# A scan stage with its results in PSUM, its norms applied on ScalarE, written-out orders and three rings of banks

**Profile.** The page is one execution under the profiler, slowest core; times in us unless marked ns, Lnnn a source line. Parts: engine busy times, 40 slices in busy tenths (PEclk is TensorE's granted clock), DMA queues, the critical chain, the costliest instruction groups (busy, mean ns, idle before and its releaser), DMA issues. The chain is left out here.

```text
span 668.7 us, 14755 instructions
## 1 busy us (share of the span) xinstructions
PE 518.1 (77%) x5262; PEld 353.7 (53%) x5262; DVE 493.8 (74%) x1397; ACT 341.6 (51%) x468; POOL 276.0 (41%) x292
## 2 busy tenths in 40 slices
PE   1588778787978887859988998859797777798960
PEld 0455446455645554625577984224443453597850
DVE  6688885877596988977278985779787547398965
ACT  1136564475656765357367872232616344387850
POOL 6006402901380002877336764113515165066760
PEclk9779998899899998779899999796969576999995
DMA  7999700000041000011467663100000001676826
GB/s 259 337 335 334 231 2 1 1 2 2 1 136 43 2 1 2 9 44 53 115 185 240 180 211 114 37 0 5 28 1 32 2 31 40 192 212 189 262 70 189
DMA packets 59502, 69.09 MB, mean 103 GB/s; under 512 B 7373, under 2 KB 46790, under 8 KB 59174
## 3 DMA queue, kind: packets, MB, share of 16 engines
q1 hardware_dynamic: 54886, 58.76, 29.1%
q0 software_dynamic: 4544, 9.38, 4.1%
HBM read 37.23 MB, written 30.88 MB: 102 GB/s over the span
## 5 line engine op out<-in xcount | busy, mean ns | idle before, releaser
L743 POOL DMA_INDIRECT y_dram<-arena,goes_to x78 | 93.5, 1199 | 72.7 <-DVE goes_to L1809 69.6
L788 ACT ACTIVATE probs<-ps 128x768 f32<-128x768 f32 (+1 forms) x96 | 82.6, 883 | 66.4 <-PE ps L1084 66.2
L1549 DVE TENSOR_REDUCE row_maxima<-ps 128x2 f32<-128x256 f32 (+3 forms) x128 | 98.3, 816 | 24.4 <-PE ps L1059 23.9
L601 POOL TENSOR_TENSOR rstd<-var_eps,minus_half 128x4 f32<-128x4 f32 x16 | 17.0, 1064 | 183.4 <-DVE var_eps L1486 183.4
L735 POOL DMA_INDIRECT rows_dram<-probs,idx x64 | 67.8, 1060 | 48.2 <-DVE idx L1749 30.6
L920 ACT ACTIVATE arena<-ps,up_back 128x512 f32<-128x512 f32 x78 | 53.5, 686 | 38.8 <-PE ps L1310 38.6
L1324 PE MATMUL ps<-w,probs 128*128 x312 | 59.9, 273 | 11.9 <-issue 6.9
L1310 PE MATMUL ps<-arena 128*128 128x128 f16 x936 | 65.0, 219 | 1.8 <-DMA arena<-weights_dram 1.5
L1310 PEld LDWEIGHTS ps<-arena 128*128 128x128 f16 x936 | 58.6, 97 | 12.0 <-DMA arena<-weights_dram 2.2
L1815 DVE SCALAR_TENSOR_TENSOR probs<-arena,hid_scale,probs 128x512 f16<-128x512 f32 x78 | 58.6, 751 | 4.5 <-ACT probs L925 4.4
L925 ACT ACTIVATE probs<-arena,hid_scale 128x512 f16<-128x512 f32 x78 | 56.3, 722 | 2.5
(11 more groups left out here) (247 smaller groups left out, 1163.8 us busy)
## 6 DMA issues: line engine op xcount, KB each, us to landing
arena<-weights_dram SPq DMA_DIRECT2D x78, 256.0 KB
rows_dram<-grids SPq DMA_DIRECT2D x2, 8840.0 KB, 43.8
qk_sb<-rows_dram SPq DMA_DIRECT2D x78, 65.0 KB
arena<-in_w SPq DMA_DIRECT2D x2, 2304.0 KB
arena<-y_dram SPq DMA_DIRECT2D x32, 128.0 KB, 2.9
weights_dram<-w SPq DMA_DIRECT2D x2, 1152.0 KB, 6.7
y_dram<-arena,goes_to POOLq DMA_INDIRECT x78
x_all<-in_x SPq DMA_DIRECT2D x4, 256.0 KB, 8.2
```

The lines of the kernel that those rows point to most:

```text
L743: nc.gpsimd.indirect_dma_start(y_dram.ap(), bass.IndirectOffsetOnAxis(ap=goes_to[:, n % YT:n % YT + 1], axis=0), y_t[:, n % YT, :], None). ...
L788: nc.scalar.activation(probs[:, n % 2, :, PROB_AT[u]:PROB_AT[u] + size], ps[:, of:of + 2, 0:size], ACT.Exp).then_inc(slot_free[slot_of(("T ...
L1549: ins = nc.vector.tensor_reduce(row_maxima[:, t, 2 * p:2 * p + 2], ps[:, of:of + 2, o:o + keys], AX.X, ALU.max)
```

**Starting point.**

| | us |
|---|---|
| median of 3 runs (669.21 to 672.91) | 672.85 |
| the profiled execution, its own time | 670.51 |
| its span | 668.7 |
| TensorE busy | 518.1 |
| VectorE busy | 493.8 |
| ScalarE busy | 341.6 |
| GpSimd busy | 276.0 |

**Task.**

```python
def _L0_attn_b_ref(x, A, Bm, Cm, Dv, W_dt, conv_w, W_in, W_out):
    residual = x
    proj = jnp.einsum('bld,ed->ble', x, W_in)
    x_conv, x_ssm = jnp.split(proj, 2, axis=-1)
    # x_conv: depthwise convolution of 3 steps along l
    ...
    dt = jax.lax.stop_gradient(jnp.mean(x_ssm, axis=-1))
    dtv = dt[..., None] * W_dt[:, 0]
    a = jnp.einsum('ble,en->bln', dtv, A)
    u = jnp.einsum('ble,en->bln', dtv * x_ssm, Bm)
    # m_seq: m = a_t * m + u_t along l
    ...
    y = jnp.einsum('bln,ne->ble', m_seq, Cm) + Dv * x_ssm
    gate = jax.nn.sigmoid(y)
    z = x_conv * gate + y * (1.0 - gate)
    return jnp.einsum('ble,de->bld', z, W_out) + residual

def _L0_ffn_ref(x, Wg, bg, bias, W1, b1, W2, b2, Ws1, bs1, Ws2, bs2):
    scores = jax.nn.sigmoid(xf @ Wg.T + bg + bias)
    top_scores, top_idx = jax.lax.top_k(scores, TOP_K)   # 2 of 8 experts
    # weights: top_scores at top_idx
    ...
    h = jax.nn.gelu(jnp.einsum('td,ehd->teh', xf, W1) + b1, approximate=False)
    eo = jnp.einsum('teh,edh->ted', h, W2) + b2
    combined = jnp.einsum('ted,te->td', eo, weights)
    shared = jax.nn.gelu(xf @ Ws1.T + bs1, approximate=False) @ Ws2.T + bs2
    return (shared + combined).reshape(b, s, d)

x = x + _L0_attn_a_ref(_layernorm(x), ...)
x = x + _L0_ffn_ref(_layernorm(x), ...)
x = x + _L0_attn_b_ref(_layernorm(x), ...)
x = x + _L0_ffn_ref(_layernorm(x), ...)
```

**Modification.** The loop of the scan stage is replaced by lists written out for each engine. The projection of the direct term is scaled by Dv in its weights (`win_dv`) and adds up with the state's product in one PSUM bank, so that `y` is read from PSUM by ScalarE's sigmoid and VectorE's two operations. The norms of the stage are applied by ScalarE, as scale times x plus shift, with the shift made by GpSimd. GpSimd combines the tile results of batches 2 and 3. ScalarE writes the high half of the tokens from PSUM. `z` has two buffers, the normed tokens four. In the stage the banks form three rings: two banks for y, three for the convolution's projection and the shared expert's up, three for the rest. Fillers are put ahead of TensorE's waits in the stage. The diff, cut:

```diff
+RINGS = {"all": (7, 1, 3, 5, 6, 2, 4, 0), "y": (0, 1), "wide": (2, 3, 4), "rest": (5, 6, 7)}
+def ring_of(unit):
+    if unit[0] == "y":
+        return "y"
+    if unit[0] == "xc" or unit[0] == "su" and unit[1] == 1:
+        return "wide"
+    if unit[0] in ("sx", "dt", "mo") or unit[0] in ("gx", "gg", "gr", "rt", "sd", "ba") and unit[1] == 1:
+        return "rest"
+    return "all"
...
+            def root_and_shift(n):
+                inverse_root(n)
+                pool.wait_ge(rstd_ready, n + 1)
+                nc.gpsimd.tensor_tensor(shift[:, n % NORMS], mean[:, n % NORMS], rstd[:, n % NORMS], ALU.mult).then_inc(shift_ready, 1)
+            def far_link(ins, count):
+                ins.then_inc(far_step, 1)
+                pool.wait_ge(far_step, count)
+            def combine(b):
+                for t in range(TT):
+                    pool.wait_ge(gathered[b * TT + t], 16)
+                at = 2 * (b - NEAR)
+                far_link(nc.gpsimd.tensor_tensor(yg[:, b], yg[:, b], wts[:, 0, b].unsqueeze(3).broadcast_to([P, TT, 2, D]), ALU.mult), at + 1)
+                far_link(nc.gpsimd.tensor_tensor(yg[:, b, :, 0, :], yg[:, b, :, 0, :], yg[:, b, :, 1, :], ALU.add), at + 2)
+                nc.gpsimd.tensor_tensor(x_all[:, b], x_all[:, b], yg[:, b, :, 0, :], ALU.add).then_inc(far_combined, 1)
+            def residual(b):
+                pool.wait_ge(xsf_ready, TT * (b + 1))
+                nc.gpsimd.tensor_tensor(x_all[:, b], x_all[:, b], xsf[:, b], ALU.add).then_inc(residual_ready, 1)
...
+            scan_norm, last_norm = 2 * B, 3 * B
+            root_and_shift(scan_norm)
+            combine(2)
+            root_and_shift(scan_norm + 1)
+            combine(3)
+            root_and_shift(scan_norm + 2)
+            residual(0)
+            root_and_shift(scan_norm + 3)
+            residual(1)
+            root_and_shift(last_norm)
+            split_rows(1, 0)
+            residual(2)
+            root_and_shift(last_norm + 1)
+            scatter(1, 0)
+            split_rows(1, 1)
+            residual(3)
+            root_and_shift(last_norm + 2)
+            scatter(1, 1)
+            split_rows(1, 2)
+            root_and_shift(last_norm + 3)
+            scatter(1, 2)
+            split_rows(1, 3)
+            scatter(1, 3)
...
+            def tokens_T_high(b):
+                of = take2(("gx", 1, b))
+                act.wait_ge(x16_ready, B + b - 1)
+                nc.scalar.copy(xnT2[:, b % 2, :], ps[:, of, :]).then_inc(xnT_ready, 1)
+                if b >= 2:
+                    before = ("su", 1, b - 2, C - 1)
+                    act.wait_ge(bank_full[bank_of(before)], count_of(before))
+                nc.scalar.copy(x16T[:, b % 2, 0, :], ps[:, of, :]).then_inc(bank_free[of], 1)
+            def apply(n, src, to, ready):
+                act.wait_ge(shift_ready, n - 2 * B + 1)
+                for t in range(TT):
+                    nc.scalar.activation(to[:, t, :], src[:, t, :], ACT.Identity, bias=shift[:, n % NORMS, t:t + 1],
+                                         scale=rstd[:, n % NORMS, t:t + 1]).then_inc(ready, 1)
+            def scan_apply(b):
+                apply(2 * B + b, x_all[:, b], xsf[:, b], xsf_ready)
+            def last_apply(b):
+                if b >= 2:
+                    before = ("gx", 1, b - 2)
+                    act.wait_ge(bank_full[bank_of(before)], count_of(before))
+                    act.wait_ge(rows_ready, B + b - 1)
+                apply(3 * B + b, x_all[:, b], xf[:, b % 2], xf_ready)
...
             def scan_gates(b):
-                for c in range(2):
-                    act.wait_ge(bank_free[bank_of(("y", b, c))], count_of(("y", b, c)))
+                for c in (1, 0):
+                    of = take2(("y", b, c))
+                    if c == 0:
+                        act.wait_ge(diff_ready, 2 * b + 1)
                     if b >= 1:
-                        act.wait_ge(z_ready, 2 * (b - 1) + c + 1)
-                    nc.scalar.activation(gate[:, c, :], y[:, c, :], ACT.Sigmoid).then_inc(gate_ready, 1)
+                        before = ("y", b - 1, c)
+                        act.wait_ge(bank_free[bank_of(before)], count_of(before))
+                    nc.scalar.activation(gate[:, c, :], ps[:, of, :], ACT.Sigmoid).then_inc(gate_ready, 1)
...
+            scan_apply(0)
+            scan_first(0)
+            scan_step(0)
+            scan_centre(0)
+            scan_apply(1)
+            scan_first(1)
+            scan_gates(0)
+            scan_apply(2)
+            scan_step(1)
+            scan_centre(1)
+            scan_first(2)
+            scan_apply(3)
+            scan_first(3)
+            last_apply(0)
+            scan_gates(1)
+            tokens_T_high(0)
+            gates(1, 0)
+            scan_step(2)
+            shared_hidden(1, 0, first_half)
+            shared_hidden(1, 0, second_half)
+            last_apply(1)
...
             def tokens_T(r, b):
                 g = r * B + b
                 to = give2(("gx", r, b))
+                if r == 1:
+                    stay_awake(to, 3)
...
+                    for t in range(TT):
+                        pe.wait_ge(combined, t + 1)
+                        stay_awake(to, 2)
+                    for ready in (var_ready, rstd_ready):
+                        pe.wait_ge(ready, 2 * B + 1)
+                        stay_awake(to, 3)
                 for t in range(TT):
                     pe.wait_ge(xsf_ready, b * TT + t + 1)
-                    mm = pe.transpose(ps[:, to, t * P:(t + 1) * P], xsf[:, b % 2, t, :], ident[:])
+                    mm = pe.transpose(ps[:, to, t * P:(t + 1) * P], xsf[:, b, t, :], ident[:])
                 full(("sx", b), mm)
-            def scan_project(b):
+            def scan_step(b):
                 to = give2(("dt", b))
+                stay_awake(to, 2)
                 read2(("sx", b))
                 read2(("wa",))
-                pe.wait_ge(late_in, 64)
+                pe.wait_ge(late_in, 80)
                 read2(("sw",))
-                mm = pe.matmul(ps[0:STEP_AT + N, to, :], step_w[:], xsT[:, b % 2, :], start=True, stop=True)
+                mm = pe.matmul(ps[0:STEP_AT + N, to, :], step_w[:], xsT[:, b, :], start=True, stop=True)
                 full(("dt", b), mm)
-                for name, k in (("xs", 2), ("xc", 0)):
-                    for c in range(2):
-                        to = give2((name, b, c))
-                        mm = pe.matmul(ps[:, to, :], win[:, (k + c) * P:(k + c + 1) * P], xsT[:, b % 2, :], start=True, stop=True)
-                        full((name, b, c), mm)
+            def scan_conv(b):
+                for c in range(2):
+                    to = give2(("xc", b, c))
+                    read2(("sx", b))
+                    mm = pe.matmul(ps[:, to, :], win[:, c * P:(c + 1) * P], xsT[:, b, :], start=True, stop=True)
+                    full(("xc", b, c), mm)
...
+            def scan_direct(b):
+                pe.wait_ge(win_dv_ready, 1)
+                for c in range(2):
+                    to = give2(("y", b, c))
+                    read2(("sx", b))
+                    pe.matmul(ps[:, to, :], win_dv[:, c * P:(c + 1) * P], xsT[:, b, :], start=True, stop=False, skip_group_check=True)
             def scan_outputs(b):
                 pe.wait_ge(state_ready, b + 1)
                 for c in range(2):
-                    to = give2(("y", b, c))
-                    mm = pe.matmul(ps[:, to, :], cm[:, c * P:(c + 1) * P], state[:, b % 2, :], start=True, stop=True)
+                    mm = pe.matmul(ps[:, bank_of(("y", b, c)), :], cm[:, c * P:(c + 1) * P], state[:, b % 2, :], start=False, stop=True,
+                                   skip_group_check=True)
                     full(("y", b, c), mm)
             def scan_project_back(b):
                 to = give2(("mo", b))
-                for c in range(2):
-                    pe.wait_ge(z_ready, b * 2 + c + 1)
+                stay_awake(to, 3)
+                for c in (1, 0):
+                    read2(("y", b, c))
                     for t in range(TT):
-                        mm = pe.matmul(ps[:, to, t * D:(t + 1) * D], z[:, c, t * P:(t + 1) * P], wout[:, c, :],
-                                       start=(c == 0 and t == 0), stop=(c == 1), skip_group_check=True)
+                        mm = pe.matmul(ps[:, to, t * D:(t + 1) * D], z_of(b)[:, c, t * P:(t + 1) * P], wout[:, c, :],
+                                       start=(c == 1 and t == 0), stop=(c == 0), skip_group_check=True)
                 full(("mo", b), mm)
...
+            scan_first(0)
+            scan_step(0)
+            scan_conv(0)
+            scan_direct(0)
+            scan_first(1)
+            scan_outputs(0)
+            scan_conv(1)
+            scan_step(1)
+            scan_first(2)
+            scan_project_back(0)
+            scan_direct(1)
+            scan_first(3)
+            scan_outputs(1)
+            tokens_T(1, 0)
```

(251 more changed lines are left out.)

135 lines of the change are left out of this document (47 added, 88 removed).

**Effect.** Run time went down by 6.7%.

| | before | after |
|---|---|---|
| median, us (10 runs each) | 672.79 (668.10 to 674.15) | 629.50 (623.47 to 635.23) |
| ratio, 95% interval | | 0.9333, 0.9298 to 0.9368 |
| profiled execution, its own time | 670.51 | 624.93 |
| its span | 668.7 | 623.0 |
| VectorE busy | 493.8 | 480.2 |

The medians are of all ten runs; the ratio compares the fast runs alone, which leaves out the changed kernel's four slowest (633.85 to 635.23 us).

What follows compares the result with a forecast made beforehand. The prediction took VectorE's fixed list order with its waits, then a serial tail, to bound the scan stage. Fewer VectorE operations and removed waits gave some 20 us: 672.85 less 20, about 652 us, range 637 to 666.

Steps and rivals of the forecast that it cites:

- No engine is full: Scan stage, 150 us from 430: VectorE busy 102.98, TensorE 115.47; VectorE's fixed list order with waits sets the length.
- 19.3 us of work leave VectorE: Scan stage: norm applies (up to 7.8 us), y products (6.0) and combining two batches (5.5) leave VectorE.
- The last root comes some 20 us sooner: Scan stage: the last batch's norm root comes some 20 us sooner through fewer VectorE operations and removed waits.
- the removed waits: Scan stage: hand-written orders remove waits such as VectorE's 13.6 us before adding the shared result.
- The tail stays near 33 us: Behind the last batch's root: apply, gates, choice, rows sent; stays near 33 us, as GpSimd sends two batches' rows serially.
- 22 more fillers of 557 ns: After the scan stage's head: fillers grow from 42 to some 64, about 12 us of TensorE, mostly idle time.
- The strongest other way: Scan stage: batches wait at ScalarE's and TensorE's hand-overs, 12 us of fillers land on the path: 685 us; slower, chance 0.07.

**Why the prediction fell short.**

The prediction named the right way and the right length of the tail, and less than half of the gain: 652 us, 637 to 666, where 629.50 was measured.

**The main cause of the outcome is the written-out order of the engines' lists.** With the changed operations in the old loop order the kernel took 702.18 us, and 686.31 in the better of the two loops tried, 1.9% above the kernel before. With the new order, but the eight norms and the combining of two batches back on VectorE, it took 634.37, 5.5% (4.7 to 6.3) below. So the new order with the smaller moves (the y products in PSUM, the split of the tokens on ScalarE, second buffers, three rings of banks) wins 5.5 of the 6.7%, and all the moves together win nothing in either loop. Nearest to a change of the order alone are two kernels with the changed operations and without the new fillers: 632.09 us in the written-out order, 686.31 in the better loop.

A norm's root on GpSimd marks each batch's progress, and the stretch from the stage's first root to its last shows what the order did: before, VectorE idled for 33.15 of 127.51 us there; after, for 8.07 of 83.31; in the new order with the norms and the combining back, for 5.91 of 86.80. In this last kernel VectorE still had 13.5 us less to do there than before (94.36 to 80.89), so not all of its gain is the order's; the order with all the work of the kernel before was not run.

How the order does it: each engine works through its list and stops at the first operation whose input is late. Before, in each iteration, VectorE's adding of the shared expert's result stood between one batch's last norm and the split of its tokens, and it waited for TensorE; VectorE's own applying of norms waited for GpSimd's roots. The waits of the kernel before from 417 to 558 us (us in total, times, the longest):

```profile
DVE x_all L1791 <- PE ps L1277: 13.6, 3, 4.6
DVE heads_arena L1492 <- POOL rstd L601: 8.2, 5, 3.5
```

Of these, 9.0 and 4.7 us lie between the first root and the last; the rest of the 33.15 is in smaller waits. In the new lists the four batches' scans run ahead and the shared expert's work follows one or two batches later, when its inputs are there: before the adding of its result (`shared_add`) VectorE then idles 0.0 us. In the better loop with the new operations the same wait was 31.2 us in four batches, 19.1 in the kernel before. All four engines' lists were changed together; that VectorE's is the one that counts is read from its waits, and no run shows it by itself. The Trainium skill, "PSUM — Partial Sum Buffer", section "Engine vs sequencer instructions", says that the queues of ScalarE, VectorE and GpSimd are strict first-in, first-out; these waits agree with it.

Point by point:

- *No engine is full, VectorE's list and its waits set the length.* The first half is right: from the stage's first norm root to its last, VectorE was busy for 94.36 of 127.51 us and TensorE, fillers included, for 98.26. The second fits the kernels told above, in which VectorE's idle time and the stretch went up and down together.
- *19.3 us of work leave VectorE.* Near: 94.36 to 75.24, 19.1 us, in that stretch; over the whole stage 117.0 to 102.1, 14.9 us, since 4.1 us of work were pushed behind the last root (18.85 to 22.91 us there) and some operations grew longer (below). That the 19.1 comes so near is in part luck.
- *The last root comes some 20 us sooner, from fewer operations and removed waits.* This is the step that failed. The 20 us are hardly more than the 19.3 of work, so the removed waits stood in the sum at under 1 us, without a reason, though the prediction itself had named 13.6 us of one of them; both added would have been 32.9. Measured from the stage's first root, the last came 44.2 us sooner: 19.1 of less work and 25.1 of less idle time (33.15 to 8.07). And the two terms aren't prices that add up by themselves: with VectorE busy for 80.89 us instead of 75.24 in the new order, the stretch grew by 3.5 us only; with 73.58 in the old one, it grew to 142.18.
- *The tail stays near 33 us, since GpSimd must still send the last two batches' rows one after the other.* The number is right: 33.3 before, 33.4 after, from the last root to the second tile's products (the first tile's, where the stage really ends, start at 575.45 and 530.14 us, so 30.8 and 31.9). The reason holds only in part. Before, one batch's sends stood behind the last root, at 557.80 to 568.91 us, and the chain that ended last went through them; the batch before had been sent just ahead of the root. After, the root stands ahead of both batches' sends, which run from 500.08 to 524.27, and the chain that ended last goes round them: through VectorE and TensorE with the shared expert, the choice and the map, until 522.34. So another chain happened to be as long.
- *22 more fillers of 557 ns, about 12 us of TensorE, mostly in idle time.* The count is right, 88 from the first root to the first tile's store, 66 before; the 12 us were 3.1 (21.48 to 24.61 us busy), with the granted clock of that part at 0.94 in place of 0.78. They cost no time that could be seen. Taken out again they left the time at 632.09 us, and that kernel's interval (0.9287 to 0.9486) holds the changed kernel's 0.9333; put into the kernel before alone they left it at 674.47, ratio 1.0037 (0.9992 to 1.0083).
- *The strongest other way, hand-overs that make batches wait, 685 us.* It did not happen in the change, but the new operations in the old order do end there, at 686.31 and 702.18 us. That 686 is so near 685 is chance: the 685 counted 12 us of new fillers, which those two kernels don't have.

**What to carry to other kernels.**

Where no engine is full, price the idle time ahead of each operation of the busiest list, from mark to mark of the repeated chain, and not only the work that leaves it: here 25 of 44 us were idle time. An operation whose input comes late is to be put where its input has long been there, a batch or two further on, before work is moved between engines; in an order that did not suit them, the same changed operations took 1.9% more than the kernel before. A higher clock of TensorE won nothing here; before products are spent on it, ask whether TensorE's products are what the next step waits for.

**What the runs showed of the hardware.**

A clock that rose without a gain in time. From first to last root the granted clock, a mean over its levels of 1.2 and 2.4 GHz, was 0.84 of full speed in the changed kernel without its new fillers and 0.94 with them; TensorE's real products took 74.6 and 62.2 us (busy time less that of the fillers), the stretch 83.97 and 83.31 us.

Small operations of VectorE grew while GpSimd combined. `mean_sum`, `mean` and `var_eps` are steps from a norm's statistics to its root. Groups by line, first of the changed kernel from 415 to 514 us:

```profile
L1664 DVE SCALAR_TENSOR_TENSOR var_eps<-sq_sum,mean_dif 128x4 f32<-128x4 f32 x7 | 3.8, 541 | 0.2
L1659 DVE TENSOR_TENSOR mean_sum<-stats 128x4 f32<-128x4 f32 x7 | 2.4, 340 | 0.2
```

and of the kernel with the combining back on VectorE, from 414.76 to 501.56 us:

```profile
L1649 DVE TENSOR_TENSOR mean_sum<-stats 128x4 f32<-128x4 f32 x7 | 1.2, 168 | 0.2
L1654 DVE SCALAR_TENSOR_TENSOR var_eps<-sq_sum,mean_dif 128x4 f32<-128x4 f32 x7 | 1.1, 162 | 0.2
```

The same seven operations of four elements a partition take 541 and 340 ns on average in the kernel in which GpSimd combines, 162 and 168 in the other. The rise sits in single ones: two `var_eps` of 1.24 and 1.75 us and one `mean_sum` of 1.39, the others take about 0.16. In time order, VectorE and GpSimd in the changed kernel:

```profile
417.76 1.39 DVE L1659 TENSOR_TENSOR mean_sum<-stats 128x4 f32<-128x4 f32 x1
419.07 0.15 DVE L1660 TENSOR_TENSOR mean_dif<-stats 128x4 f32<-128x4 f32 x1
```

```profile
417.23 1.90 POOL L740 TENSOR_TENSOR arena<-arena,wts 128x1024 f32<-128x1024 f32 x1 [0.94 <-DMA arena<-y_dram]
419.20 1.27 POOL L741 TENSOR_TENSOR arena<-arena 128x512 f32<-128x512 f32 x1
```

`mean_sum` ends at 419.15, where GpSimd's product of 1.90 us ends, at 419.13. So part of what left VectorE came back as longer operations: 2.7 us for the seven `var_eps` and 1.2 for the seven `mean_sum`. The Trainium skill, "SBUF — State Buffer", section "Who interferes with whom", says that VectorE and GpSimd share one pair of ports, which is locked for a whole instruction, and that a VectorE operation with two SBUF inputs can be blocked by a GpSimd operation that reads SBUF; the two ends 0.02 us apart agree with it. The two long `var_eps` and one `mean` of 1.17 us end so too, each within 0.03 us of an end on GpSimd; `mean` has one input in SBUF, so the rule on two inputs does not explain it.
